# A decoder's experts' stage: the last attention's key and value weights are split at the head of the experts' stage instead of during routing, and the second expert's second weights are requested early

## The chip, the cores and the metric

The kernel runs on one core of one Trainium2 chip. The metric is device time in microseconds (us) of that core, lower is better. The engines are called as the profile calls them: PE (TensorE matmul), PEld (TensorE weight load), DVE (VectorE), ACT (ScalarE), POOL (GpSimd), SP (SyncE, which here only issues DMAs); a q behind a name (SPq, ACTq) is that engine's sequencer issuing a DMA.

## The reference, cut to what matters

The whole is a two-layer decoder on x of 16 batches x 256 tokens x 512 channels: attention, cross-attention, a mixture of experts; then a linear attention, a cross-attention and a linear layer. The change lies in the mixture of experts and beside it:

```
logits = einsum('bsd,ed->bse', layernorm(x), gate_w) + gate_b       # 32 experts
probs  = softmax(logits over the tokens)
vals, idx = top 8 tokens of each expert and batch
merged = sum of the 8 tokens, weighted by vals                      # [16, 32, 512]
h = gelu([merged, 1] @ w1[e])      # w1: 32 x 513 x 2048
o = [h, 1] @ w2[e]                 # w2: 32 x 2049 x 512
out = scatter-add of o * vals back to the tokens
...
K = ctx_1024 @ Wk.T + bk           # keys and values of the LAST cross-attention:
V = ctx_1024 @ Wv.T                # computed beside the experts, from ctx alone
```

## The kernel before

All of it is in `expert_phase`, which has two phases one behind the other, each ended by a barrier of all engines.

**Routing** (`Phase "route"`). The 16 batches are taken in groups of four. For each batch DVE takes statistics (`stats_of`, one batch ahead), POOL a power, DVE normalizes (`apply`), PE transposes (`transposes`) and ACT copies the transposed x out (`taken`). For each group PE makes logits, DVE adds the bias (`logits_out`), ACT takes the exponentials (`exps`), DVE picks the top 8 (`choose`), and PE, ACT and DVE merge the tokens (`choice`, `merge`, `to_channels`, `merged_out`). All x is loaded at once into room that weights take later: batches 0 to 7 into `w1_s[1]`, batches 8 to 15 into `w2_s[1]` (`x_of`). The order on each engine is the order of the code; nothing is scheduled.

In the same loops the weights wk and wv of the last cross-attention (512x512 each) are split into a high part (`kv_w[.][0]`, a copy by ACT to a format with fewer bits) and a low part (`kv_w[.][1]`, the difference, by DVE). This goes in eight pieces of 128 rows (256 KB), through a stage of three pieces `kv_stage`, at the batches of `KV_AT`; SP loads a piece when the third one before it has been split (`kv_lo`).

**Experts** (`Phase "experts"`). A loop of 16 turns, two experts each (slots s = 0, 1). In a turn PE does `hidden` (w1), `keys`, `output` (w2) for slot 0 and the same for slot 1, with `values` in place of keys, and in each turn the context of one batch (`c_t`) is split too and multiplied with `kv_w`. SP requests for each turn the next context, when the one before has been split (`c_lo`), and then for each slot w1 when `hidden` has read the old one (`h_full`) and w2 when `output` has (`o_full`). w1 and w2 of an expert are 4 MB each. The weights of experts 0 and 1 are requested in routing: w1 and w2 of expert 0 behind all x, w1 of expert 1 after two merges, w2 of expert 1 behind the last merge, as its room holds x until then. At the head of this phase DVE waits for a small load (`bk_in`) ahead of `tokens(0, 0)`, on which the first `hidden` waits. A semaphore of the same name as a tile counts its loads.

In the rows below `moe_w` is any of the w1/w2 buffers, `moe_b` w1's last row, `moe_wkh`, `moe_wkl`, `moe_wvh` and `moe_wvl` the split weights, `experts_cTh` and `experts_cTl` the split context, `route_sm` the sums of the exponentials.

Of the kernel before, what the change touches and what calls it, by code (L numbers as in the profile page):

```python
# [18 lines left out]
F32R = mybir.dt.float32r  # L19
# [3 lines left out]
ALU = mybir.AluOpType  # L23
ACT = mybir.ActivationFunctionType
AX = mybir.AxisListType

P = 128
# [851 lines left out]
def expert_phase(nc, n_batch, x_in, consts, gate_w, gate_b, w1, w2, sel_d, out_d, ctxT, wk, bk, wv, keys_d, values_d):  # L879
# [9 lines left out]
    with Phase(nc, "moe") as ph:  # L889
# [7 lines left out]
        b1_s = [ph.sb(f"b1_{i}", [Q, 512]) for i in range(2)]  # L897
        kv_w = [[ph.sb(f"{n}{i}", [P, KD, D], F32R) for i in "hl"] for n in ("wk", "wv")]
        kv_lo = ph.sem("kv_lo")
        w1_in = [ph.sem(f"w1_in{i}") for i in range(2)]  # L900
# [6 lines left out]
        def load_w2(sp, e, s):  # L907
            sp.dma_start(w2_s[s][:, :, :, :], w2[e, 0:HID].rearrange("(n p q) m -> p n q m", n=Q, q=NQ)).then_inc(w2_in[s], 16)
# [4 lines left out]
        with Phase(nc, "route") as r:  # L913
# [4 lines left out]
            gb = r.sb("gb", [P, 1])  # L918
            xT = r.sb("xT", [P, G, KD, S])
            stats = r.sb("stats", [P, 2, T, 6])  # L920
            mv = r.sb("mv", [P, 2, T, 2])
# [9 lines left out]
            tokens_sb = r.sb("tokens", [P, 2, D])  # L931
            kv_stage = r.sb("kv_stage", [P, 3, D])
            kv_in = [r.sem(f"kv_in{i}") for i in range(2 * KD)]
            kv_hi = r.sem("kv_hi")


            KV_AT = (4, 5, 6, 8, 9, 10, 12, 13)
            x_ok = [r.sem(f"x_ok{n}") for n in range(n_batch)]
# [8 lines left out]
            def x_of(n):  # L947

                flat = w1_s[1][:, :, :].rearrange("p k j -> p (k j)") if n < HALF else w2_s[1][:, :, :, :].rearrange("p n q m -> p (n q m)")
                return flat[:, n % HALF * T * D:(n % HALF + 1) * T * D].rearrange("p (t d) -> p t d", t=T)  # L950

            @block.sync
            def _(sp):
# [4 lines left out]
                for n in range(1, n_batch):  # L958
                    sp.dma_start(x_of(n), x_in[n].rearrange("(t p) d -> p t d", p=P)).then_inc(x_ok[n], 16)
                def load_rows(i):  # L960
                    if i >= 3:
                        sp.wait_ge(kv_lo, i - 2)
                    sp.dma_start(kv_stage[:, i % 3, :], (wk, wv)[i // KD][i % KD * P:(i % KD + 1) * P, :]).then_inc(kv_in[i], 16)

                for i in range(3):
                    load_rows(i)
                load_w1(sp, 0, 0)
                load_w2(sp, 0, 0)
                for g in range(NG):
                    sp.wait_ge(step, N_STEP * (g + 1))  # L970
                    sp.dma_start(sel_d[g * G:(g + 1) * G].rearrange("b e s -> (b e) s"), pr[:, g, :]).then_inc(stored, 16)
                    for i in range(3 + 3 * g, min(6 + 3 * g, 2 * KD)):
                        load_rows(i)

                    if g == NG // 2:
                        sp.wait_ge(m_full, NG // 2)
                        load_w1(sp, 1, 1)
                sp.wait_ge(m_full, NG)
                load_w2(sp, 1, 1)
                sp.wait_ge(stored, 16 * NG)  # L980
# [10 lines left out]
            def _(dve):  # L991
# [44 lines left out]
                for n in range(n_batch):  # L1036
# [8 lines left out]
                    if g >= 1 and n % G == 0:  # L1045
                        merged_out(g - 1)
                    if n - 2 in KV_AT:
                        i = KV_AT.index(n - 2)
                        dve.wait_ge(kv_hi, i + 1)
                        dve.tensor_tensor(kv_w[i // KD][1][:, i % KD, :], kv_stage[:, i % 3, :], kv_w[i // KD][0][:, i % KD, :],  # L1050
                                          ALU.subtract).then_inc(kv_lo, 1)
                logits_out(NG - 1)
# [5 lines left out]
            def _(act):  # L1058
# [24 lines left out]
                for n in range(n_batch):  # L1083
# [6 lines left out]
                    if g >= 0 and n % G == 3:  # L1090
                        summed(g)
                    if n in KV_AT:
                        i = KV_AT.index(n)
                        act.wait_ge(kv_in[i], 16)
                        act.activation(kv_w[i // KD][0][:, i % KD, :], kv_stage[:, i % 3, :], ACT.Copy).then_inc(kv_hi, 1)
                exps(NG - 1)
# [71 lines left out]
        with Phase(nc, "experts") as r:  # L1168
# [12 lines left out]
            hidT = r.sb("hidT", [P, 2, NQ, P])  # L1181
            o_sb = r.sb("o_sb", [P, 2, D])
            stored = [r.sem(f"stored{i}") for i in range(2)]
            rows_in, bk_in, c_in, c_hi, c_lo, kv_full, kv_ok, k_stored, v_stored = (
# [6 lines left out]
            def _(sp):  # L1191
                sp.dma_start(rows[:, :, :], consts["rows"]).then_inc(rows_in, 16)
                sp.dma_start(bk_c[:, :], bk).then_inc(bk_in, 16)
                sp.dma_start(c_t[:, :, :], ctxT[0].rearrange("(k p) s -> p k s", p=P)).then_inc(c_in, 16)
                with sp.Fori(1, E // 2) as i:
# [14 lines left out]
            def _(pe):  # L1210
# [5 lines left out]
                pe.wait_ge(rows_in, 16)  # L1216
                pe.wait_ge(kv_lo, 2 * KD)

# [28 lines left out]
                def keys(i, half):  # L1247

                    pe.wait_ge(kv_ok, 4 * i + half + 1)
                    for j in range(2):  # L1250
# [25 lines left out]
            def _(act):  # L1276
# [3 lines left out]
                act.sem_inc(k_stored, 16)  # L1280
                act.sem_inc(v_stored, 16)
                with act.Fori(0, E // 2) as i:

# [25 lines left out]
            def _(dve):  # L1309
# [48 lines left out]

                tokens(0, 0)
                with dve.Fori(0, E // 2 - 1) as i:  # L1360
                    for s in range(2):
                        expert(i, s, False)
# [913 lines left out]
```

## Time and profile before

| | us |
|---|---|
| median of 3 runs | 3515.82 |
| lowest, highest | 3511.73, 3518.59 |
| the profiled execution, its own time | 3515.65 |
| its span, first to last instruction | 3513.9 |
| what lies around the span | 1.75 |
| routing, in the span | 1732.6 to 1826.8 |
| experts, in the span | 1827.7 to about 2520 |

The profile is of one execution. A row of the page's part 2 has 40 slices of 87.85 us each; routing is slices 20 and 21 in the main, the experts slices 21 to 29 (the first is 1).

### The profile page before, as it was taken

The page shows a single profiled execution, that of the slowest core. Times are in us where ns is not written, and L with a number is a line of the kernel's source. Part 1 is how long each engine was busy: PE and PEld are TensorE (multiplying, and loading weights), DVE is VectorE, ACT ScalarE, POOL GpSimd, SP SyncE. Part 2 cuts the span into 40 slices and gives each one's busy share as a digit, 9 for nine tenths or more (in the row PEclk, how much of TensorE's full clock was granted, in tenths as well). Part 3 has the DMA queues.
Part 4 walks back from the last instruction along what each step waited for, and adds up shares of the span by engine and source line. Part 5 has one row for each costly group of instructions (what it writes and reads, how often), then busy time and mean ns, then how long its engine had stood idle before and what let it go on. Part 6 is the DMA issues. An engine that isn't in the chain of part 4 may idle for free. (4 is left out here: it accounts for less than half of the span.)

```text
span 3513.9 us, 72200 instructions
## 1 busy us (share of the span) xinstructions
PE 3089.8 (88%) x23752; PEld 2314.2 (66%) x23768; DVE 2106.1 (60%) x5257; ACT 1400.9 (40%) x4587; POOL 1315.8 (37%) x1962
## 2 busy tenths in 40 slices
PE   6999999999996999999758777777699987988897
PEld 5888888888884777877534333333377765666664
DVE  6666666666764788788552111111266666888885
ACT  4444444444443555555331111111111116676664
POOL 2544544544541444444210000000022225777776
PEclk9999999999997999999869988888899998999998
DMA  3001001001002111111359999999711213222221
GB/s 129 19 18 36 18 18 36 18 18 36 18 19 91 45 63 48 57 62 48 126 235 419 426 425 425 425 425 425 299 60 67 70 51 108 76 73 72 77 70 40
DMA packets 151161, 456.14 MB, mean 130 GB/s; under 512 B 13332, under 2 KB 65816, under 8 KB 130616
## 3 DMA queue, kind: packets, MB, share of 16 engines
q1 hardware_dynamic: 130104, 434.33, 32.0%
q10 hardware_dynamic: 20992, 20.98, 1.7%
q8 instruction: 36, 0.59, 0.1%
q14 instruction: 29, 0.24, 0.0%
HBM read 399.69 MB, written 55.57 MB: 130 GB/s over the span
## 5 line engine op out<-in xcount | busy, mean ns | idle before, releaser
L413 POOL TENSOR_TENSOR cross_prob<-cross_prob,cross_rsum 128x128 f32<-128x128 f32 (+1 forms) x512 | 256.0, 530 | 349.3 <-DVE cross_rsum L797 349.1
L413 POOL TENSOR_TENSOR self_prob<-self_prob,self_rsum 128x128 f32<-128x128 f32 (+1 forms) x512 | 285.6, 584 | 246.1 <-DVE self_rsum L797 246.0
L1796 POOL TENSOR_TENSOR last_prob<-last_prob,last_rsum 128x256 f32<-128x256 f32 x512 | 299.1, 616 | 85.0 <-DVE last_rsum L2131 82.9
L654 ACT ACTIVATE self_prob<-self_S,self_neg_max 128x128 f32<-128x128 f32 (+1 forms) x512 | 212.0, 425 | 199.5 <-DVE self_neg_max L789 199.4
L1225 PE MATMUL experts_H<-moe_w,experts_tok 128*32 128x512 f32 x1024 | 172.5, 836 | 127.8 <-DMA moe_b<-in_L_ffn_w 116.2
L407 POOL TENSOR_TENSOR self_QK_T<-self_QK_T,self_turned 128x512 f32<-128x512 f32 x128 | 164.6, 1286 | 293.8 <-DVE self_QK_T L752 292.0
L1448 POOL MEMSET norm_minus_half<- 128x2 f32 x1 | 0.1, 100 | 692.7 <-POOLq L53 692.7
L2006 ACT ACTIVATE last_prob<-last_S,last_neg_max 128x256 f32<-128x256 f32 x512 | 237.7, 485 | 46.8 <-DVE last_neg_max L2127 44.8
L654 ACT ACTIVATE cross_prob<-cross_S,cross_neg_max 128x128 f32<-128x128 f32 (+1 forms) x512 | 210.2, 429 | 76.0 <-DVE cross_neg_max L789 75.1
L1342 DVE COPY experts_hidT<-experts_T 128x512 f32<-128x512 f32 x32 | 22.1, 692 | 341.0 <-PE experts_T L1236 341.0
L1937 PE MATMUL last_T<-last_ident,last_prob 128*128 128x128 f32 x1024 | 165.5, 285 | 54.6 <-DVE last_probT L2136 31.1
L1225 PEld LDWEIGHTS experts_H<-moe_w,experts_tok 128*32 128x32 f32 x1024 | 42.1, 146 | 237.2 <-issue 178.3
L1937 PEld LDWEIGHTS last_T<-last_ident,last_prob 128*128 128x128 f32 x1024 | 113.8, 142 | 116.9 <-DVE last_probT L2136 40.8
L2127 DVE TENSOR_REDUCE last_neg_max<-last_S 128x2 f32<-128x512 f32 x256 | 167.2, 679 | 15.8 <-PE last_S L1917 15.7
L809 DVE SCALAR_TENSOR_TENSOR self_zTl<-self_Z,self_bv_c,self_zTh 128x256 fp32r<-128x256 f32 x128 | 61.2, 478 | 181.0 <-ACT self_zTh L670 181.0
L73 PE MATMUL self_A<-self_xTh,self_wqh 128*128 128x256 f32 x512 | 151.4, 296 | 15.5 <-DVE self_V L759 10.9
L789 DVE TENSOR_REDUCE self_neg_max<-self_S 128x1 f32<-128x128 f32 (+1 forms) x512 | 153.6, 346 | 4.8 <-issue 4.2
L789 DVE TENSOR_REDUCE cross_neg_max<-cross_S 128x1 f32<-128x128 f32 (+1 forms) x512 | 153.2, 348 | 1.1
L558 PE MATMUL cross_T<-cross_ident,cross_prob 128*128 128x128 f32 x768 | 133.1, 282 | 17.6 <-ACT cross_probT L661 11.3
L73 PE MATMUL self_A<-self_xTh,self_wkh 128*128 128x256 f32 x512 | 148.0, 289 | 0.0
L670 ACT ACTIVATE self_zTh<-self_Z,self_bv_c 128x256 fp32r<-128x256 f32 x128 | 60.9, 476 | 213.8 <-PE self_Z L575 213.8
L75 PE MATMUL self_A<-self_xTh,self_wql 128*128 128x256 f32 x512 | 145.5, 284 | 0.0
(313 smaller groups left out, 9795.2 us busy)
## 6 DMA issues: line engine op xcount, KB each, us to landing
moe_w<-in_L_ffn_w SPq DMA_DIRECT2D x64, 4096.0 KB, 36.5
self_x_t<-in_x SPq DMA_DIRECT2D x16, 512.0 KB, 3.6
self_res<-in_x SPq DMA_DIRECT2D x16, 512.0 KB, 3.6
x<-self_res SPq DMA_DIRECT2D x16, 512.0 KB, 2.8
cross_x_t<-x SPq DMA_DIRECT2D x16, 512.0 KB
cross_c_t<-in_ctx SPq DMA_DIRECT2D x16, 512.0 KB, 6.3
cross_res<-x SPq DMA_DIRECT2D x16, 512.0 KB, 3.6
x<-cross_res SPq DMA_DIRECT2D x16, 512.0 KB, 2.8
```

What stands on the lines that cost most here:

```text
L73: pe.matmul(out, ah, bh, start=first, stop=False)
L75: mm = pe.matmul(out, al, bh, start=False, stop=last)
L407: pool.tensor_tensor(to, to, turned.rearrange("p a s -> p (a s)"), ALU.add).then_inc(rot_ok, 1)
L413: ins = pool.tensor_tensor(pr, pr, rsum[:, h, t:t + 1].to_broadcast([P, KQ[t]]), ALU.mult)
L558: mm = pe.transpose(TP[:, o:o + P], prob[:, h % NP, SOFF[t] + k * P:SOFF[t] + (k + 1) * P], ident[:, :])
L654: ins = act.activation(prob[:, h % NP, SOFF[t]:SOFF[t] + KQ[t]], SC[h % G][:, SOFF[t]:SOFF[t] + KQ[t]], ACT.Exp, bias=neg_max[:, h, t:t + ...
L789: ins = dve.tensor_reduce(neg_max[:, h, t:t + 1], SC[h % G][:, SOFF[t]:SOFF[t] + KQ[t]], AX.X, ALU.max, negate=True)
L1225: pe.matmul(HP[s][32 * n:32 * n + 32, :], tok[:, s, k, :], w1_s[s][:, k, n * 512:(n + 1) * 512], start=(k == 0), stop=False, tile_position ...
L1796: ins = pool.tensor_tensor(pr, pr, rsum[:, h, t:t + 1].to_broadcast([P, S]), ALU.mult)
L1937: mm = pe.transpose(TP[:, o:o + P], prob[:, h % NP, t * S + k * P:t * S + (k + 1) * P], ident[:, :])
L2006: ins = act.activation(prob[:, h % NP, t * S:(t + 1) * S], SC[h % G][:, t * S:(t + 1) * S], ACT.Exp, bias=neg_max[:, h, t:t + 1], scale=1. ...
L2127: dve.tensor_reduce(neg_max[:, h, :], SC[h % G][:, :].rearrange("p (t k) -> p t k", t=T), AX.X, ALU.max, negate=True).then_inc(max_ok, 1)
```

## The change

The split of wk and wv leaves routing. The stage `kv_stage`, `KV_AT` and the eight loads, copies and differences go from it. Batches 8 to 15 of x get room of their own, `x_late` (32 KB per partition), so w2 of expert 1 no longer shares room with x and is requested with the weights of expert 0. The split weights `kv_w` become tiles of the experts' phase, and the split is done at its head in four halves of 256 rows (512 KB) that pass through the two output tiles `k_sb` and `v_sb`: ACT copies ahead of its loop, DVE takes the differences behind the first `tokens`, SP requests half 2 and 3 when half 0 and 1 have been split, with the first context between. PE's wait for the split weights moves from ahead of its loop into `keys`.

```diff
@@ expert_phase, routing
-            kv_stage = r.sb("kv_stage", [P, 3, D])
-            KV_AT = (4, 5, 6, 8, 9, 10, 12, 13)
+            x_late = r.sb("x_late", [P, n_batch // 2 * T * D])
...
-                flat = w1_s[1]... if n < HALF else w2_s[1][:, :, :, :].rearrange("p n q m -> p (n q m)")
+                flat = w1_s[1]... if n < HALF else x_late[:, :]
...
-                for i in range(3):
-                    load_rows(i)
                 load_w1(sp, 0, 0)
                 load_w2(sp, 0, 0)
+                load_w2(sp, 1, 1)
                 for g in range(NG):
                     sp.wait_ge(step, N_STEP * (g + 1))
                     sp.dma_start(sel_d[g * G:(g + 1) * G].rearrange("b e s -> (b e) s"), pr[:, g, :]).then_inc(stored, 16)
-                    for i in range(3 + 3 * g, min(6 + 3 * g, 2 * KD)):
-                        load_rows(i)
...
-                sp.wait_ge(m_full, NG)
-                load_w2(sp, 1, 1)
...
-                    if n - 2 in KV_AT:                                   # DVE, in the loop over batches
-                        i = KV_AT.index(n - 2)
-                        dve.wait_ge(kv_hi, i + 1)
-                        dve.tensor_tensor(kv_w[i // KD][1][:, i % KD, :], kv_stage[:, i % 3, :], kv_w[i // KD][0][:, i % KD, :],
-                                          ALU.subtract).then_inc(kv_lo, 1)
...
-                    if n in KV_AT:                                       # ACT, in the loop over batches
-                        i = KV_AT.index(n)
-                        act.wait_ge(kv_in[i], 16)
-                        act.activation(kv_w[i // KD][0][:, i % KD, :], kv_stage[:, i % 3, :], ACT.Copy).then_inc(kv_hi, 1)
@@ expert_phase, experts
+            kv_w = [[r.sb(f"{n}{i}", [P, KD, D], F32R) for i in "hl"] for n in ("wk", "wv")]
+            def kv_stage(i):
+                flat = k_sb[:, :, :].rearrange("p g s -> p (g s)") if i % 2 == 0 else v_sb[:, :, :, :].rearrange("p g t c -> p (g t c)")
+                return flat.rearrange("p (k n) -> p k n", k=2)
...
-                sp.dma_start(c_t[:, :, :], ctxT[0].rearrange("(k p) s -> p k s", p=P)).then_inc(c_in, 16)
+                for i in range(4):
+                    if i >= 2:
+                        sp.wait_ge(kv_lo, i - 1)
+                    sp.dma_start(kv_stage(i), (wk, wv)[i // 2][i % 2 * S:(i % 2 + 1) * S, :].rearrange("(k p) n -> p k n", p=P)).then_inc(kv_in[i], 16)
+                    if i == 1:
+                        sp.dma_start(c_t[:, :, :], ctxT[0].rearrange("(k p) s -> p k s", p=P)).then_inc(c_in, 16)
...
-                pe.wait_ge(kv_lo, 2 * KD)
...
                 def keys(i, half):
+                    pe.wait_ge(kv_lo, 4)
...
+                for i in range(4):                                       # ACT, ahead of its loop
+                    act.wait_ge(kv_in[i], 16)
+                    act.activation(kv_half(0, i), kv_stage(i), ACT.Copy).then_inc(kv_hi, 1)
...
                 tokens(0, 0)
+                for i in range(4):                                       # DVE, ahead of its loop
+                    dve.wait_ge(kv_hi, i + 1)
+                    dve.tensor_tensor(kv_half(1, i), kv_stage(i), kv_half(0, i), ALU.subtract).then_inc(kv_lo, 1)
```

SP, which issues all these loads in order, from the last loads of x to the loop over the experts. Before (`moe_w_0` and `moe_w_1` are the buffers of slot 0 and 1; 128x8192 is w1, 128x4x2048 is w2):

```order
L959 DMA moe_w_1<-x 128x2x512 x15
L963 DMA route_kv_stage<-in_L_xattn_Wk 128x512 x3
L904 DMA moe_w_0<-in_L_ffn_w 128x8192
L905 DMA moe_b_0<-in_L_ffn_w 4x512
L908 DMA moe_w_0<-in_L_ffn_w 128x4x2048
L971 DMA sel<-route_pr 128x256
L963 DMA route_kv_stage<-in_L_xattn_Wk 128x512
...
L908 DMA moe_w_1<-in_L_ffn_w 128x4x2048
L49 UNCONDITIONAL_BRANCH
L1190 UNCONDITIONAL_BRANCH
L1192 DMA experts_rows<-in_rows 4x128
L1193 DMA experts_bk_c<-in_L_xattn_bk 128x4
L1194 DMA experts_c_t<-in_ctx 128x4x256
```

The same place of SP in the changed kernel:

```order
L952 DMA route_x_late<-x 128x2x512 x8
L902 DMA moe_w_0<-in_L_ffn_w 128x8192
L903 DMA moe_b_0<-in_L_ffn_w 4x512
L906 DMA moe_w_0<-in_L_ffn_w 128x4x2048
L906 DMA moe_w_1<-in_L_ffn_w 128x4x2048
...
L1177 DMA experts_rows<-in_rows 4x128
L1178 DMA experts_bk_c<-in_L_xattn_bk 128x4
L1182 DMA experts_k_sb<-in_L_xattn_Wk 128x2x512
L1182 DMA experts_v_sb<-in_L_xattn_Wk 128x2x512
L1184 DMA experts_c_t<-in_ctx 128x4x256
L1182 DMA experts_k_sb<-in_L_xattn_Wv 128x2x512
L1182 DMA experts_v_sb<-in_L_xattn_Wv 128x2x512
```

The 4 MB of w2 of slot 1 moved from the end of routing to behind w2 of slot 0, and four loads of half a weight stand around the first context's load, ahead of everything that the loop requests.

ACT in routing before, between the merge of the first group and the choice of the second (`exps` is L1069, `taken` L1065, a copy of the split L1095):

```order
L1081 ACTIVATE route_tokens<-route_M 128x512
L1065 ACTIVATE route_xT<-route_X 128x512 x2
L1095 ACTIVATE moe_wkh<-route_kv_stage 128x512
L1069 ACTIVATE route_pr,route_sm<-route_pr,route_nm 128x256
L1065 ACTIVATE route_xT<-route_X 128x512 x2
L1095 ACTIVATE moe_wvh<-route_kv_stage 128x512
```

The L1095 rows are gone after the change and the rest stays in its order, so the exponentials stand directly behind the copies of the transposed x. ACT at the head of the experts' phase in the changed kernel:

```order
L1274 ACTIVATE experts_wkh<-experts_k_sb 128x1024
L1274 ACTIVATE experts_wkh<-experts_v_sb 128x1024
L1274 ACTIVATE experts_wvh<-experts_k_sb 128x1024
L1274 ACTIVATE experts_wvh<-experts_v_sb 128x1024
...
L1280 ACT_TABLE_LOAD
L1280 ACTIVATE experts_cTh<-experts_c_t 128x512 x2
```

The four copies are new and stand ahead of the table load and of the context's two copies, which were ACT's first work in this phase before.

## Rows read from the trace of the kernel before

**Rows 1.** The page's row of what the DMAs moved, 40 slices.

```profile
GB/s 129 19 18 36 18 18 36 18 18 36 18 19 91 45 63 48 57 62 48 126 235 419 426 425 425 425 425 425 299 60 67 70 51 108 76 73 72 77 70 40
```

**Rows 2.** Windows: stretch, its length, busy time by engine, granted clock, DMA share, GB/s.

```profile
1836.00:1843.00 7.00, 5.61 (x36) 1.30 (x40) 1.49 (x3) 2.43 (x3) 0.00 (x0) 0.66 0.25 80
1843.00:1846.00 3.00, 3.00 (x28) 2.43 (x21) 0.00 (x0) 1.88 (x2) 0.00 (x0) 1.00 0.88 289
1846.00:2505.00 659.00, 510.72 (x3469) 252.75 (x3469) 111.36 (x217) 74.05 (x91) 0.00 (x0) 0.90 1.01 424
```

**Rows 3.** Timeline of SP's queue: start, length of the issue, what.

```profile
1732.56 0.37 SPq L954 DMA_DIRECT2D moe_w<-x  x1
1805.51 0.43 SPq L904 DMA_DIRECT2D moe_w<-in_L_ffn_w  x1
1824.33 0.38 SPq L908 DMA_DIRECT2D moe_w<-in_L_ffn_w  x1
1828.46 0.43 SPq L1194 DMA_DIRECT2D experts_c_t<-in_ctx  x1
1841.81 0.39 SPq L1197 DMA_DIRECT2D experts_c_t<-in_ctx  x1
1843.84 0.36 SPq L904 DMA_DIRECT2D moe_w<-in_L_ffn_w  x1
1851.86 0.39 SPq L908 DMA_DIRECT2D moe_w<-in_L_ffn_w  x1
```

**Rows 4.** Timeline of routing, its first two groups.

```profile
1760.71 0.16 DVE L1020 RECIPROCAL route_sm<-route_sm 128x1 f32<-128x1 f32 x1 [0.40 <-ACT route_pr L1069]
1765.22 0.68 DVE L1050 TENSOR_TENSOR moe_wkl<-route_kv_stage,moe_wkh 128x512 fp32r<-128x512 f32 x1
1776.28 1.08 ACT L1065 ACTIVATE route_xT<-route_X 128x512 f32<-128x512 f32 x2 [2.26 <-PE route_X L1112]
1779.13 1.00 DVE L1007 TENSOR_SCALAR moe_w<-moe_w,route_mv,route_rstd 128x512 f32<-128x512 f32 x2
1781.80 0.63 ACT L1095 ACTIVATE moe_wkh<-route_kv_stage 128x512 fp32r<-128x512 f32 x1 [4.44 <-DMA route_kv_stage<-in_L_xattn_Wk]
1782.96 0.16 DVE L1020 RECIPROCAL route_sm<-route_sm 128x1 f32<-128x1 f32 x1 [2.83 <-ACT route_pr L1069]
```

**Rows 5.** Timeline of the experts' head.

```profile
1837.14 0.20 DVE L1317 COPY experts_tok<-moe_merged 128x64 f32<-128x64 f32 x1 [10.35 <-DMA experts_bk_c<-in_L_xattn_bk]
1837.39 5.27 PE L1225 MATMUL experts_H<-moe_w,experts_tok 128*32 128x512 f32 x32 [11.65 <-DVE experts_tok L1317]
1839.69 1.15 ACT L1287 ACTIVATE experts_cTh<-experts_c_t 128x512 fp32r<-128x512 f32 x2
1840.35 1.29 DVE L1322 TENSOR_TENSOR experts_cTl<-experts_c_t,experts_cTh 128x512 fp32r<-128x512 f32 x2 [3.02 <-ACT experts_cTh L1287]
1843.57 0.39 PE L73 MATMUL experts_KV<-experts_cTh,moe_wkh 128*128 128x256 f32 x1
1846.56 0.65 PE L1236 MATMUL experts_T<-moe_ident,experts_hid 128*128 128x128 f32 x4
```

**Rows 6.** Operations elsewhere: a larger split, loads, a table load, logits at two clocks.

```profile
2530.51 1.91 ACT L1513 ACTIVATE norm_wkh<-norm_w_stage 128x2048 fp32r<-128x2048 f32 x1 [25.28 <-DMA norm_w_stage<-in_L_attn_Wk]
2533.73 2.28 DVE L1572 TENSOR_TENSOR norm_wkl<-norm_w_stage,norm_wkh 128x2048 fp32r<-128x2048 f32 x1
self_x_t<-in_x SPq DMA_DIRECT2D x16, 512.0 KB, 3.6
1736.77 1.29 DVE L995 BATCH_NORM_STATS2 route_stats<-moe_w 128x6 f32<-128x512 f32 x2 [8.37 <-DMA moe_w<-x]
1838.39 1.28 ACT L1287 ACT_TABLE_LOAD   x1 [13.46 <-DMA experts_c_t<-in_ctx]
1753.09 3.64 PE L1122 MATMUL route_L<-route_xT,route_gateT 128*32 128x256 f32 x32 [0.69 <-ACT route_xT L1065]
1814.31 1.90 PE L1122 MATMUL route_L<-route_xT,route_gateT 128*32 128x256 f32 x32
```

More of the change, by code:

```diff
@@ L897, in expert_phase @@
         b1_s = [ph.sb(f"b1_{i}", [Q, 512]) for i in range(2)]
-        kv_w = [[ph.sb(f"{n}{i}", [P, KD, D], F32R) for i in "hl"] for n in ("wk", "wv")]
-        kv_lo = ph.sem("kv_lo")
         w1_in = [ph.sem(f"w1_in{i}") for i in range(2)]
@@ L931, in expert_phase @@
             tokens_sb = r.sb("tokens", [P, 2, D])
-            kv_stage = r.sb("kv_stage", [P, 3, D])
-            kv_in = [r.sem(f"kv_in{i}") for i in range(2 * KD)]
-            kv_hi = r.sem("kv_hi")
-            KV_AT = (4, 5, 6, 8, 9, 10, 12, 13)
             x_ok = [r.sem(f"x_ok{n}") for n in range(n_batch)]
@@ L947, in x_of @@
             def x_of(n):
-                flat = w1_s[1][:, :, :].rearrange("p k j -> p (k j)") if n < HALF else w2_s[1][:, :, :, :].rearrange("p n q m -> p (n q m)")
+                flat = w1_s[1][:, :, :].rearrange("p k j -> p (k j)") if n < HALF else x_late[:, :]
                 return flat[:, n % HALF * T * D:(n % HALF + 1) * T * D].rearrange("p (t d) -> p t d", t=T)
@@ L959, in _ @@
                     sp.dma_start(x_of(n), x_in[n].rearrange("(t p) d -> p t d", p=P)).then_inc(x_ok[n], 16)
[L960 to L963, printed above, removed]
-                for i in range(3):
-                    load_rows(i)
                 load_w1(sp, 0, 0)
                 load_w2(sp, 0, 0)
+                load_w2(sp, 1, 1)
                 for g in range(NG):
@@ L1182, in expert_phase, with kv_half @@
             o_sb = r.sb("o_sb", [P, 2, D])
+            kv_w = [[r.sb(f"{n}{i}", [P, KD, D], F32R) for i in "hl"] for n in ("wk", "wv")]
+            kv_in = [r.sem(f"kv_in{i}") for i in range(4)]
+            kv_hi, kv_lo = r.sem("kv_hi"), r.sem("kv_lo")
+            def kv_stage(i):
+                flat = k_sb[:, :, :].rearrange("p g s -> p (g s)") if i % 2 == 0 else v_sb[:, :, :, :].rearrange("p g t c -> p (g t c)")
+                return flat.rearrange("p (k n) -> p k n", k=2)
+            def kv_half(part, i):
+                return kv_w[i // 2][part][:, i % 2 * 2:i % 2 * 2 + 2, :]
             stored = [r.sem(f"stored{i}") for i in range(2)]
```

## The prediction

> **What bounds the kernel now.** I read the page's slices first: in one stretch alone, slices 22 to 28, the DMAs move 419 to 426 GB/s, and everywhere else they move far less [rows 1]. That stretch is the experts' loop. The windows say the same from the side of the engines: from 1846 to 2505 us PE is busy 510.7 of 659 us, DVE 111, ACT 74, and the DMA share is 1.01 at 424 GB/s [rows 2]. So this stage ends when its last weights have landed, and 424 GB/s x 659 us = 279.4 MB stand between the moment at which the flow becomes dense and that end. What a change does here is read from that moment: work on an engine inside the loop is free, and each us by which the dense flow begins earlier or later moves the end by a us.
>
> When does it begin? The queue of SP has it [rows 3]: w2 of expert 1 is requested at 1824.33, at the end of routing, the context of turn 1 at 1841.81, w1 of expert 2 at 1843.84. 4.19 MB at 424 GB/s is 9.9 us, so that w2 is through at about 1836, and the window 1836 to 1843 shows 80 GB/s; from 1843 to 1846 it is 289 GB/s [rows 2], 0.87 MB, which is the context (0.52 MB) and 0.35 MB of w1. Counted back at 424 GB/s, the context began to flow at about 1843.2, 1.4 us after its request, and w1 of expert 2 at about 1845.2, 1.4 us after its own. Those 7 us of a nearly empty queue belong to a chain: the context is split (copies 1839.69, differences 1840.35 plus 1.29, to 1841.64), SP wakes and requests [rows 3, 5]. Its start hung on routing's end and on the first loads of the phase. Routing is a chain of DVE, PE and ACT, not of DMAs, but for one place below.
>
> So there are two terms: by how much routing ends earlier, and by how much the head of the experts' stage grows.
>
> **Term 1, routing.** Eight differences leave DVE, eight copies leave ACT. A difference takes 0.68 us, and the next instruction starts some 0.60 after it [rows 4], where the first of the eight stands. Which lie on the path? I followed each group of four batches from one `logits_out` to the next. First group: the one ahead of `stats_of(8)`, on which `apply(7)`, its transposes, the merge and the logits hang, counts 0.60; the next one falls into DVE's wait for the logits. The exponentials stood behind a copy on ACT, and DVE waited 0.40 for them [rows 4], of which I take 0.34 as gained. Second group: here is the large one. ACT had finished the transposed x at 1777.36 and then sat 4.44 us until 1781.80 for a piece of wk, which was behind 8 MB of weights in the queue; the exponentials were queued behind that copy. DVE wanted them at 1780.13, after `apply(9)`, and got on at 1782.96 [rows 4]: 2.83 us. Without the copy they are ready at about 1778.1, before DVE wants them, so the 2.83 go whole, and the two differences on this group's path add 1.2. Third group: one difference, 0.60; the next is hidden, since PE is behind at the two last transposes. Last group: nothing. Sum 0.94 + 4.03 + 0.60 = **5.6 us** off routing. The other edits in routing cost nothing: x_late only changes addresses, and the early 4 MB of w2 meets no load that anything in routing waits for, since all x was requested before it and the pieces of wk are gone. If that cover were missing, a wait like the 4.44 us one is the price. SP may stand at that issue; behind it are only stores that routing doesn't wait for until its end and w1 of expert 1, which was requested at 1805.51 [rows 3], after two merges.
>
> **Term 2, the head.** I count in the clock of before (the phase's first request 0.7 us ahead of the context's at 1828.46, so at 1827.74; all shifts with term 1). SP now requests rows, bk, half 0, half 1, context, and half 0 goes out when the context did, at 1828.46 [rows 3].
>
> Loads: 512 KB alone landed in 3.6 us; the first x of routing, first in a fresh phase, was requested at 1732.56 and used at 1736.77, 4.2 us [rows 3, 6]. I take 4.2 for half 0, 1.25 more for each 0.52 MB behind it at 424 GB/s, and 3.9 for a load in the middle of the chain.
>
> Copies and differences: 128x512 takes 0.63 on ACT and 0.68 on DVE [rows 4], 128x2048 takes 1.91 and 2.28 [rows 6]; on the straight line between them 128x1024 is 1.06 and 1.22.
>
> Chain: half 0 lands 1832.7, copied 1833.8, difference 1835.05; half 2 requested 1835.1, lands 1839.0. Half 1 lands 1834.0, difference 1836.3; half 3 requested 1836.4, lands 1840.3, copied 1841.4, difference 1842.6. Behind the last copy ACT loads a table (1.28, [rows 6]) to 1842.7, then the context's copies; from their start to the end of the context's differences it was 1841.64 - 1839.69 = 1.95 [rows 5], so **1844.65**, against 1841.64: +3.0 for the request of the turn 1 context. w1 of expert 2 was held until 1843.84 by `hidden` [rows 3, 5]; it is now free earlier and follows the context by 0.6 (an issue alone takes 0.4 [rows 3]). Flow: context from 1846.2 to 1847.45, w1 of expert 2 from then on, against 1845.2 before. **Term 2 is +2.3 us.** Bounds: landings of 3.6 throughout take 0.9 off it (two rounds), landings as slow as the 9 us that the load of bk needed behind a 4 MB weight (requested just ahead of 1828.46, used 1837.14 [rows 3, 5]) would add up to 10.
>
> At one place the Trainium skill bears on this. The trace hid seven of the eight small loads and showed 4.44 us of wait for one [rows 4]; the head exposes two rounds of load, copy and difference. "DMA: Bandwidth & Descriptors", in Rules for kernel authors, advises to issue a DMA early, compute, and wait on its semaphore late, so that the fixed setup cost overlaps. By that rule alone the new place is the worse one, by two landings, 7.8 us, and the sum would be above zero; by the rows those landings run while the DMA queue had been idle or busy with a weight that is now gone, so only 2.3 us of them reach the flow.
>
> PE: `hidden` of expert 0 starts when bk has landed, at about 1832 and not 1837.39, and takes 6.2 (1837.39 to 1843.57, where keys follow), to about 1838; then PE waits for the split until about 1844.8, where keys began at 1843.57 [rows 5]. `output` follows and w2 of expert 2, requested at 1851.86 before [rows 3], comes at 1853.1 or later; w1 is flowing until 1857.4, so a request until 1856.0 leaves no gap. The wait in `keys`, 32 times, is met after the first and lies in a loop that waits for weights.
>
> **Sum.** -5.6 + 2.3 = -3.3 us on the profiled execution's 3515.65 (span 3513.9 and 1.75 around it), which is 0.17 under the median of the runs, 3515.82. Forecast: **3512.4**, 0.1% faster, too little to tell: 0.2%, some 7 us, is about what a measurement of this kernel can tell from no change.
>
> **Rivals.**
>
> *A cold PE opens a gap.* Before, `hidden` ended into keys without a pause; now PE idles some 6.5 us between them. Logits at the low level took 3.64 us, 1.90 at the high one [rows 6], and the window with the idle PE had a granted clock of 0.66, the one behind it 1.00 [rows 2]. If PE falls to 1.2 GHz, keys (1843.57 to 1846.56, 3.0 us [rows 5]) need up to 2.9 more: w2 of expert 2 is requested at 1856.0, just in time. If `output` runs low too, 3 us later still, and that is a gap in the flow: sum about -0.4, 3515.3. "TensorE: Matmul & The Clock Gate", in What's actually happening, says that an idle PE is throttled and that activity releases it; the low clock at the start of `hidden` agrees. For it: the pause. Against: `hidden` itself turned from low to high on its way, so keys should.
>
> *The head is shorter.* Nothing is in the way of w1 of expert 2 but the context's split. If the loads and splits ran fast enough to be ready with `hidden` (about 1838.2), w1 would be requested 5.6 us earlier than before: -5.6 - 5.4 = -11.0, 3504.6. Against it: two full rounds in series, because the stage holds two halves, and the table load behind them. Halfway, or with PE at a higher clock in routing's merges (some 0.7 us in the second group), it passes -7.
>
> *Weights still flow at the head (slower).* If w1 of expert 1, requested 5.6 us earlier than 1805.51 but behind w2 of expert 1 in the queue, were not through when the halves are requested, they would land as bk did. All of 4 MB in front is +9.9: -3.3 + 9.9 = +6.6, 3522.3, and both rounds slow pass 3523. It decides from 3.3 us of delay (no gain) and 10.3 (slower by 0.2%). Against: the piece of wk that stood behind the first 8 MB landed at 1781.80 [rows 4], so 4 MB more are through by about 1791.7, and w1, requested at about 1799.9, by 1811.2, ten us ahead of the phase (1822.2).
>
> *No change*: the halves' landings are some 3 us longer in sum than I take, the gain is eaten: 3515.7.
>
> **How the numbers follow.** Forecast (-5.5 to -1) 0.55; no change or cold PE (-1 to +5) 0.19; between -5.5 and -7, 0.05; shorter head (past -7) 0.13; weights at the head (past +5) 0.08, of which 0.07 past +7 us. That gives faster 0.13, same 0.80, slower 0.07; the medians of three runs lay within 7 us of each other before, so I move 0.03 from the middle to faster and 0.02 to slower. Range: half of the shorter head and the slower case left out, 3506.5 to 3519.
>
> **What would show it.** The phase's first request at about 1822.2 (1827.74 less 5.6); no wait of ACT for a weight and `route_sm` not waiting in the second group; the first context's split done 16.9 us behind it, at about 1839.1; w1 of expert 2 requested at about 1839.8; the window behind it at 424 GB/s without a gap; the last weights 3.3 us earlier. It is wrong if halves land in more than 4.2 us, if the flow has a gap behind w1 of expert 2, or if the time moves in a stage outside the two, which the change doesn't touch.

## The result, and the profile after

The changed kernel takes 3508.67 us (median of 20 runs, 3505.15 to 3512.48), the kernel before 3515.96 (20 runs, 3511.73 to 3522.77). Ratio 0.9979, 95% interval 0.9973 to 0.9986: 7.3 us faster, 0.2%. Forecast were 3.3 us, 3512.4. The time is inside the stated range, but the gain is twice what the sum said, and it ends at the bound of 7 us from which the prediction spoke of faster. The later runs of the same kernel gave 3508.88 and a ratio of 0.9984 (0.9975 to 0.9994).

SP's queue after the change (start, length of the issue, what), against [rows 3]:

```profile
1732.70 0.38 SPq L947 DMA_DIRECT2D moe_w<-x  x1
1795.99 0.43 SPq L902 DMA_DIRECT2D moe_w<-in_L_ffn_w  x1
1818.38 0.27 SPq L1177 DMA_DIRECT2D experts_rows<-in_rows  x1
1819.09 0.43 SPq L1182 DMA_DIRECT2D experts_k_sb<-in_L_xattn_Wk  x1
1825.56 0.37 SPq L1182 DMA_DIRECT2D experts_k_sb<-in_L_xattn_Wv  x1
1826.95 0.37 SPq L1182 DMA_DIRECT2D experts_v_sb<-in_L_xattn_Wv  x1
1835.33 0.38 SPq L1187 DMA_DIRECT2D experts_c_t<-in_ctx  x1
1835.97 0.35 SPq L902 DMA_DIRECT2D moe_w<-in_L_ffn_w  x1
1845.59 0.39 SPq L906 DMA_DIRECT2D moe_w<-in_L_ffn_w  x1
```

Two distances carry the result. **Routing**, from its first request to that of the next phase, went from 95.2 us (1732.56 to 1827.74) to 85.7 (1732.70 to 1818.38): 9.5 us, where 5.6 were forecast (in a second profile of the same kernel it is 8.6). **The head**, from the phase's first request to the second context's, went from 14.1 to 16.95 us, and to w1 of expert 2 from 16.1 to 17.6: the forecast had 16.9 and 17.6. With the context's 1.25 us and the 1.4 us from request to flow, as the prediction counted, w1 of expert 2 flows from about 1838.0 and not from 1845.2: 7.2 us earlier by this estimate, and the medians differ by 7.3.

The flow behind it is, over the whole loop, as dense as it was (424 GB/s in both, [rows 2]); windows after the change (stretch, length, busy PE, PEld, DVE, ACT, POOL, granted clock, DMA share, GB/s):

```profile
1830.00:1834.00 4.00, 0.00 (x0) 0.00 (x0) 2.58 (x3) 3.38 (x5) 0.00 (x0) 0.50 0.03 13
1834.00:1838.00 4.00, 2.71 (x12) 2.71 (x13) 1.16 (x2) 2.23 (x3) 0.00 (x0) 0.50 0.31 91
1841.00:1850.00 9.00, 8.24 (x72) 4.57 (x76) 3.12 (x7) 0.00 (x0) 0.00 (x0) 1.00 0.95 397
1841.00:2497.00 656.00, 509.57 (x3470) 251.58 (x3471) 111.30 (x217) 74.28 (x91) 0.00 (x0) 0.90 1.01 424
```

In the first profile the next stage began 10.3 us earlier than before and the whole ended 7.0 earlier. That is scatter. The stages behind, which the change doesn't touch, took 3.3 us longer, and from the request of w1 of expert 2 to the next stage it took 677.0 us before, 674.5 after, 675.9 in a second profile of the same kernel and 676.5 in the run with w2 late, so single profiles differ by 2 us and more in the loop alone.

### The profile page after: what moved, and what is told of

It reads as the page before. It is cut to its first block and busy times, and to the rows that moved or that the text cites. A ratio compares the mean times of both kernels' runs of the same rounds, so it can differ in the third digit from the quotient of the medians.

```text
span 3506.9 us, 72220 instructions
## 1 busy us (share of the span) xinstructions
PE 3091.6 (88%) x23768; PEld 2314.5 (66%) x23768; DVE 2103.1 (60%) x5253; ACT 1398.7 (40%) x4583; POOL 1316.3 (38%) x1962
## 5 line engine op out<-in xcount | busy, mean ns | idle before, releaser
L2123 DVE TENSOR_REDUCE last_neg_max<-last_S 128x2 f32<-128x512 f32 x256 | 167.3, 680 | 16.8 <-PE last_S L1913 16.6
L1232 PE MATMUL experts_O<-moe_w,experts_hidT 128*32 128x512 f32 x1024 | 119.9, 609 | 37.8 <-DMA moe_w<-in_L_ffn_w 31.2
L558 PE MATMUL cross_T<-cross_ident,cross_prob 128*128 128x128 f32 x768 | 133.0, 282 | 17.6 <-ACT cross_probT L661 11.2
L74 PE MATMUL self_A<-self_xTl,self_wqh 128*128 128x256 f32 x512 | 145.9, 285 | 0.0
```

Source lines behind the costliest of these rows:

```text
L74: pe.matmul(out, ah, bl, start=False, stop=False)
L558: mm = pe.transpose(TP[:, o:o + P], prob[:, h % NP, SOFF[t] + k * P:SOFF[t] + (k + 1) * P], ident[:, :])
L2123: dve.tensor_reduce(neg_max[:, h, :], SC[h % G][:, :].rearrange("p (t k) -> p t k", t=T), AX.X, ALU.max, negate=True).then_inc(max_ok, 1)
```

## The experiments

All are compared with the kernel before in the same rounds, whose medians were 3515.66, 3514.58 and 3517.01 in the three groups of runs. Differences below 3 us between two medians of different groups say little.

**The change again.** No edit.

> The changed kernel once more, to see which part of the two profiles' difference repeats. In the first profile routing ended 9.4 us earlier than before, the dense flow of weights began about 6.5 us earlier, the experts' stage ended 10.3 us earlier and the whole 7.0 us earlier. If the loop over the experts and the later stages only vary from execution to execution (theory), routing's end repeats within 0.3 us, the other differences scatter by 3 us or so, and the ratio to the kernel before is again about 0.998. If the loop itself had become faster (rival), the stage takes again about 674.5 us from the request of w1 of expert 2 to the next stage's first request, against 677.0 before.

3508.88 us, ratio 0.9984 (0.9975 to 0.9994). Routing took 86.5 us, the head 17.65 to w1 of expert 2, the loop 675.9. Routing's gain and the head repeat; the loop's repeats by 1.1 us of 2.5, within the scatter. Routing's end was 0.9 us off, more than the 0.3 that I gave it: over the five profiles whose routing is that of the changed kernel (these two and three below) it lies between 85.7 and 87.7, 86.5 on average. The work is the same in all five; in the longest of them the merges took 2.6, 2.2 and 2.3 us and not 1.9, so the length of PE's instructions varies from execution to execution too.

**w2 of expert 1 late again.**

```diff
@@ SP, on the changed kernel
-                load_w2(sp, 1, 1)                    # behind load_w2(sp, 0, 0)
+                sp.wait_ge(m_full, NG)               # behind the loop over the groups
+                load_w2(sp, 1, 1)
```

> The changed kernel with w2 of expert 1 requested behind the last merge again; the rest stays. Theory (the flow begins when the chain of loads and splits at the head ends): routing ends as in the changed kernel, the halves of wk stand behind 4 MB and land some 6 us later, the context of turn 1 is requested some 6 us later: about 3514.7. Rival 1 (what counts is the bytes taken out of the stage, 9.9 us at 424 GB/s): 3518.6. Rival 2 (the early request is worth nothing): 3508.7.

3516.45 us, 1.0007 (0.9998 to 1.0016): the gain is gone. Routing took 86.1 us as in the changed kernel, so the early request does nothing for routing. The halves stood behind the 4 MB:

```profile
1813.72 0.38 SPq L906 DMA_DIRECT2D moe_w<-in_L_ffn_w  x1
1818.17 0.43 SPq L1183 DMA_DIRECT2D experts_k_sb<-in_L_xattn_Wk  x1
1827.65 1.06 ACT L1275 ACTIVATE experts_wkh<-experts_k_sb 128x1024 fp32r<-128x1024 f32 x1 [13.32 <-DMA experts_k_sb<-in_L_xattn_Wk]
1840.02 0.38 SPq L1188 DMA_DIRECT2D experts_c_t<-in_ctx  x1
```

The first half was used 9.5 us after its request instead of 4.1, and the second context was requested 22.5 us behind the phase's first request instead of 17.0: 5.5 us, of the 6 expected. The median is 7.6 above the changed kernel's (1.6 more than the theory and 2.3 less than the rival of 9.9 us), both within what two medians can be off; the rows favour the theory. It is also the prediction's slower rival in part: the 4 MB were requested 4.5 us ahead of the halves here, so some of them had flowed, and not all of the 9.9 us was in front.

**The rows of wk ahead of expert 0's weights**, on the kernel before.

```diff
@@ SP, on the kernel before
-                load_w1(sp, 0, 0)                    # ahead of the loop over the groups
-                load_w2(sp, 0, 0)
+                    if g == 0:                       # behind the second batch of rows
+                        load_w1(sp, 0, 0)
+                        load_w2(sp, 0, 0)
```

> The kernel before with one thing moved: the 8 MB of expert 0 are requested behind the second batch of rows of wk and wv, so that ACT no longer waits 4.44 us for rows; all eight copies and differences stay in routing. Theory (this wait is a large part of routing's gain): DVE's 2.83 us of wait for the exponentials go, the phase's first request comes 2.8 us earlier, 3513.1. Rival (the wait is replaced by others, or the PE clock matters more): less than 1 us.

3516.92 us, 1.0007 (0.9998 to 1.0016), a miss: nothing gained; routing took 97.3 us. The wait of 4.44 us left the second group and came back in the third, where the later rows now stood behind the weights:

```profile
1806.41 0.63 ACT L1096 ACTIVATE moe_wvh<-route_kv_stage 128x512 fp32r<-128x512 f32 x1 [4.57 <-DMA route_kv_stage<-in_L_xattn_Wv]
1807.56 0.17 DVE L1021 RECIPROCAL route_sm<-route_sm 128x1 f32<-128x1 f32 x1 [2.95 <-ACT route_pr L1070]
```

So the whole time tells nothing of the wait's worth, but the groups do. From the start of the first group's logits to the second's, the second's to the third's and the third's to the last's the kernel before took 20.1, 22.9 and 18.2 us, this run 21.5, 20.4 and 20.3: the group that lost the wait is 2.5 us shorter with a merge of 3.64 us in both, of the 2.8 that the prediction took, and the one that got it is 2.1 us longer. The run also shows three merges of 3.64 us and one of 1.92, all of the same 16 matmuls.

**The eight differences back on DVE**, on the changed kernel, without loads and copies.

```diff
@@ DVE, in routing's loop over batches
+                    if n - 2 in KV_AT:
+                        dve.wait_ge(pool_const, 2)           # POOL has filled scratch with zeros
+                        if n > 6:
+                            dve.wait_ge(again, KV_AT.index(n - 2))
+                        dve.tensor_tensor(scratch[:, 1, :], scratch[:, 0, :], scratch[:, 0, :], ALU.subtract).then_inc(again, 1)
```

> The changed kernel with eight differences of 128x512 put back on DVE in routing, at the old places, on a scratch tile (they compute nothing that is used; no loads, no copies on ACT). Own cost on the path: four of them, 0.6 us each, 2.4 us. Theory (each 0.6 us also lengthens PE's pause, and the granted clock is low in the merges): PE's pause ahead of the last transposes of a group goes back from 0.2 to 0.8 us, a merge takes 2.7 to 3.6 us instead of 1.9, and routing is 5 to 6 us longer: about 3514. Rival (only their own size): 2.4 us, 3511.1.

3516.7 us, 1.0004 (0.9995 to 1.0013), 7.8 us above the changed kernel in the same rounds and 2.7 above the theory's 3514. Routing took 91.2 us, against 85.7 to 87.7 without them: about 5 us where the four on the path are 2.4 by their own size. The rival, only their own size, 3511.1, is out. PE in the second group shows where more went. The kernel before (transposes of the third and fourth batch, merge, logits):

```profile
1787.60 1.97 PE L1112 MATMUL route_X<-moe_ident,moe_w 128*128 128x128 f32 x8 [5.45 <-DVE moe_w L1007]
1790.79 1.97 PE L1112 MATMUL route_X<-moe_ident,moe_w 128*128 128x128 f32 x8 [0.79 <-DVE moe_w L1007]
1792.68 3.64 PE L1140 MATMUL route_M<-moe_w,route_selT 128*32 128x512 f32 x16
1796.10 2.02 PE L1122 MATMUL route_L<-route_xT,route_gateT 128*32 128x256 f32 x32
```

The changed kernel:

```profile
1781.33 1.97 PE L1086 MATMUL route_X<-moe_ident,route_x_late 128*128 128x128 f32 x8 [3.40 <-DVE route_x_late L990]
1783.92 1.73 PE L1086 MATMUL route_X<-moe_ident,route_x_late 128*128 128x128 f32 x8 [0.20 <-DVE route_x_late L990]
1785.59 1.92 PE L1114 MATMUL route_M<-moe_w,route_selT 128*32 128x512 f32 x16
```

The changed kernel with the differences back:

```profile
1785.90 1.97 PE L1095 MATMUL route_X<-moe_ident,route_x_late 128*128 128x128 f32 x8 [2.53 <-DVE route_x_late L994]
1789.09 1.97 PE L1095 MATMUL route_X<-moe_ident,route_x_late 128*128 128x128 f32 x8 [0.79 <-DVE route_x_late L994]
1790.98 3.38 PE L1123 MATMUL route_M<-moe_w,route_selT 128*32 128x512 f32 x16
```

The bracket is PE's idle time ahead of the instruction. With the differences on DVE PE stands 0.8 us between the two sets of transposes, without them 0.2, and the merge of 16 matmuls takes 3.4 or 3.6 us instead of 1.9. The granted clock over 60 us, third number from the end, in the kernel before, in the changed one and here:

```profile
1752.00:1812.00 60.00, 36.98 (x244) 24.02 (x246) 41.71 (x119) 21.94 (x45) 10.07 (x11) 0.64 0.64 252
1752.00:1812.00 60.00, 37.31 (x301) 24.34 (x304) 40.06 (x119) 19.29 (x40) 9.94 (x11) 0.76 0.80 324
1752.00:1812.00 60.00, 39.82 (x262) 25.76 (x266) 43.32 (x125) 18.93 (x38) 10.42 (x12) 0.65 0.78 317
```

Which of PE's pauses tips the clock is not shown. In the third group PE has no pause between the last two sets of transposes in any of the three kernels, and its merge still took 2.7 us before, 1.9 after and 2.5 with the differences back; what differs there first is the pause ahead of that group's second batch, 3.6, 2.95 and 3.6 us.

**The same, with something for PE to do.** So far the clock as the cause is only read from the rows.

```diff
@@ PE, in routing
+            W = r.bank("W")                                  # a PSUM bank of its own
...
+                def filler(count):
+                    for i in range(count):
+                        pe.transpose(W[:, i % 4 * P:(i % 4 + 1) * P], ident[:, :], ident[:, :])
...
+                    if g >= 0 and n % G == 2:
+                        filler(8)
+                    if g >= 0 and n % G == 3:
+                        filler(2)
                     transposes(n)
...
+                filler(14)
                 choice(NG - 1)
```

> The run with the eight differences put back on DVE, with something for PE to do in its pauses: transposes of the identity into a spare bank, 8 ahead of the transposes of the third batch of a group, 2 ahead of those of the fourth, 14 ahead of the last choice. They compute nothing that is used, and PE would otherwise wait there. Theory (of the 5.1 us by which the differences lengthened routing, 2.4 are their own size on the path and 2.7 are the granted clock of PE in the merges): the merges go from 2.5 to 3.4 us to about 1.9, the last one too, and routing is some 4 us shorter than without the filler, 87 us against 91.2 from its first request to the next phase's; time about 3512. Rival (the clock is not the cause, DVE's order is): merges stay at 2.5 us and more, or get shorter without routing getting shorter; 3516.

3506.05 us, 0.9976 (0.9968 to 0.9985), 10 us below the run before it (0.28% by the two ratios). Routing took 84.3 us. PE does more work than before and finishes 7 us sooner:

```profile
1781.43 0.38 PE L1138 MATMUL route_W<-moe_ident 128*128 128x128 f32 x2
1783.47 1.09 PE L1096 MATMUL route_X<-moe_ident,route_x_late 128*128 128x128 f32 x8 [1.66 <-DVE route_x_late L995]
1784.50 1.92 PE L1124 MATMUL route_M<-moe_w,route_selT 128*32 128x512 f32 x16
...
1752.00:1812.00 60.00, 41.28 (x348) 27.68 (x340) 44.13 (x125) 19.01 (x40) 9.15 (x10) 0.87 0.77 314
```

The work of DVE and its order are the same as in the run before, all eight differences included; what was added is work for PE, and the clock went from 0.65 to 0.87. That shows that the low clock in PE's short instructions cost routing about 7 us there. The effect is larger than the 4 us I expected, since the transposes ahead of the merges also went from 1.97 to 1.09 and the last merge from 3.0 to 2.6.

**Only the last pause of routing filled**, 20 transposes ahead of the last choice of the changed kernel.

> The changed kernel with 20 transposes of the identity (unused) on PE in its pause of 3.2 us ahead of the last choice of routing. There the last merge took 3.64 us where the three before it took 1.92, and the transposes behind it 1.13 against 0.75. Theory: the pause let the clock fall, and with it filled the merge takes about 2 and routing is 2 us shorter: 3506.8. Rival: no change, 3508.8.

3505.13 us, 0.9970 (0.9959 to 0.9980). The last merge took 1.92 us against 3.64, the transposes behind it 0.75 against 1.13, and from the last group's logits to the next phase it was 10.1 us instead of 12.4: 2.3 us, where 2 were expected. The median is 3.5 us below the changed kernel's, and the rest of that is not explained by it.

**The filler on the kernel before**, nothing else.

> The kernel before with the filler on PE in routing (transposes of the identity that nothing uses: 8 ahead of a group's third batch, 2 ahead of the fourth, 14 ahead of the last choice), nothing else. It tells how much of the change's gain was the clock of PE. Theory: merges of 2.9, 3.6, 2.7 and 3.2 us go to about 1.9 each, 4.7 us, and the transposes ahead of them from 1.97 to 1.1, some 0.9 each on the path: routing some 6 us shorter, 3509. Rival (the clock gains only where the split is gone): under 2 us, 3513.

3512.65 us, 0.9987 (0.9978 to 0.9996): between the two expectations. Routing took 91.3 us against 95.2. The merge of the first group stayed at 2.9, and the wait for the rows of wk (4.78 us on ACT, 3.17 on DVE) stands, with nothing that a clock could do for it. Against the run with the differences back and the same filler (84.3) this is 7.0 us for the loads, the copies and their waits, where the two runs without filler give 4.0 (95.2 against 91.2): the terms don't simply add up.

**The filler on the changed kernel**, 20 transposes at the end.

> The changed kernel with the same filler, 20 transposes ahead of the last choice. Theory: 2.3 us in the last group as in the run with that part alone, and some 0.9 in each of the three others (transposes at the high clock): 3504. Rival: the changed kernel's own pauses were short enough, only the last group gains, 3506.5.

3503.46 us, 0.9958 (0.9945 to 0.9972), the lowest ratio of all; routing took 84.4 us. With the filler and the eight differences it was 84.3, so in these two profiles the differences cost routing nothing in sum, though each still holds DVE up by some 0.6 us; the 12 sets of transposes behind the first logits took 15.7 us in sum in the run that has them and 16.6 here. By the ratios the two runs are 0.18% apart, 6 us, by the medians themselves 2.6. What the differences cost by their own size is not settled by this.

**The head, three ways.** Four stages instead of two for the halves, the tiles of hidT and o_sb as the third and fourth:

```diff
@@ SP, at the head of the experts' phase
-                    if i >= 2:
-                        sp.wait_ge(kv_lo, i - 1)
...
```

> The changed kernel with four stages for the halves of wk and wv instead of two (the tiles for hidT and o_sb hold the third and fourth), all four requested at once. Theory (two rounds of load, copy and difference set when the context is split, and that sets when the flow begins): the second round is gone, the fourth half lands about 5 us behind the first, the context of turn 1 is requested 14.5 us behind the phase's first request instead of 17.0, and the time is 3506.3. Rival (the loads were not what the head waits for): 3508.8.

3506.29 us, 0.9970 (0.9960 to 0.9981). The second context was requested 14.6 us behind the phase's first request, as expected (14.5). That profile's routing took 87.7 us. The interval overlaps those of the changed kernel (0.9973 to 0.9986), so the shorter head shows in the rows and not surely in the time.

SP's order, w1 of slot 0 ahead of the next context:

> The changed kernel with SP's order in a turn changed: w1 of slot 0 first, then the wait for the split context and the next context. Theory: w1 of expert 2 is requested when hidden of expert 0 is done, some 10 us behind the phase's first request instead of 17.6; but w2 of expert 2 still waits for output of expert 0, which waits for the split, so the flow has a gap of 5 to 6 us behind w1 and only the rest is gained: 3508. Rival (the first request is all that counts): 8 us, 3501.

3507.84 us, 0.9979 (0.9971 to 0.9988), and the rival of 8 us is out. w1 of expert 2 was requested 9.9 us behind the phase's first request, and the flow had its hole behind it, as the theory had it:

```profile
1828.00:1840.00 12.00, 4.94 (x27) 4.16 (x20) 3.74 (x4) 6.42 (x7) 0.00 (x0) 0.60 1.03 417
1843.00:1847.00 4.00, 4.00 (x39) 1.81 (x29) 0.88 (x2) 0.00 (x0) 0.00 (x0) 1.00 0.05 15
```

Both, with the filler in routing:

> The changed kernel with all of it: the filler in routing, four stages for the halves, and w1 ahead of the next context in SP's turn. Theory: routing 4.5 us shorter; w1 of expert 2 is requested some 9 us behind the phase's first request, w2 of expert 2 some 24 us behind it, against 27.2, and the flow behind the gap begins 4 us earlier: 3500. Rival (the gap behind w1 eats the order of SP): 3502.

3503.23 us, 0.9964 (0.9950 to 0.9977); w2 of expert 2 came 25.8 us behind the phase's first request, not 24. Against the filler alone (3503.46) the head's edits are not told apart by the time. Routing has the same instructions as with the filler alone, and yet its first merge took 3.57 us here and 1.92 there: the filler does not hold the clock up in every group of every execution.

PE's order too, output of slot 0 ahead of the keys:

> The run before this one with PE's order in a turn changed too: output of slot 0 ahead of both keys, and one wait of DVE for its own four differences. Theory: output of expert 0 no longer waits for the split weights, only for ACT's gelu behind the copies; w2 of expert 2 is requested some 20.5 us behind the phase's first request, and the gap in the flow is gone: 3497. Rival (keys behind output make the later turns longer, or the flow doesn't care): 3500 or more.

3504.21 us, 0.9963 (0.9949 to 0.9977), a miss: w2 of expert 2 was requested 25.0 us behind the phase's first request, not 20.5. ACT's gelu, on which the output waits, came only 16.5 us behind that request, behind the four copies, the context's copies and two table loads. So PE had been idle for 8.3 us and ran at the low level: the output's 32 matmuls took 5.72 us, where the changed kernel needs 3.64.

```profile
1832.02 1.13 PE L1235 MATMUL experts_T<-moe_ident,experts_hid 128*128 128x128 f32 x4 [8.28 <-ACT experts_hid L1295]
1833.98 5.72 PE L1242 MATMUL experts_O<-moe_w,experts_hidT 128*32 128x512 f32 x32 [0.83 <-issue]
```

## Why the prediction was right, and where it was not

**What bounds the kernel** held. The stage of the experts ends with its last weights, and the time follows the flow's beginning to within the scatter: with w2 late the flow began 5.5 us later than in the changed kernel, and no gain over the kernel before was left that the medians could tell.

**Term 2, the head, +2.3,** held in its parts, and its sum too (w1 of expert 2 requested 17.6 us behind the phase's first request): two landings lie bare at the head, and yet the requests of the second context and of w1 moved by 2.9 and 1.5 us only. Half 0 was used 4.1 us after its request (4.2 taken), half 2 after 3.6 (3.9), the copy 1.06 (1.06) and the difference 1.23 (1.22):

```profile
1823.22 1.06 ACT L1274 ACTIVATE experts_wkh<-experts_k_sb 128x1024 fp32r<-128x1024 f32 x1 [7.98 <-DMA experts_k_sb<-in_L_xattn_Wk]
1824.31 1.23 DVE L1355 TENSOR_TENSOR experts_wkl<-experts_k_sb,experts_wkh 128x1024 fp32r<-128x1024 f32 x1 [3.74 <-ACT experts_wkh L1274]
1829.19 1.06 ACT L1274 ACTIVATE experts_wvh<-experts_k_sb 128x1024 fp32r<-128x1024 f32 x1 [3.53 <-DMA experts_k_sb<-in_L_xattn_Wv]
1833.87 1.29 DVE L1315 TENSOR_TENSOR experts_cTl<-experts_c_t,experts_cTh 128x512 fp32r<-128x512 f32 x2 [0.72 <-ACT experts_cTh L1280]
```

**Term 1, routing, -5.6, was mis-sized**; it measured -7.5 to -9.5. The step that failed is the one that followed each group on DVE and ACT and took PE's durations as fixed ("Sum 0.94 + 4.03 + 0.60"). From one start of the logits to the next the three groups got shorter by 2.5, 6.0 and 1.5 us, each by 0.9 to 2 us more than its part of that sum, and in each the merge got shorter too (2.9 to 1.9, 3.6 to 1.9, 2.7 to 1.9). The waits behind the copies went as forecast: DVE's 0.40 and 2.83 us for the exponentials are gone. But putting the differences back cost about 5 us and not 2.4, and the filler took that back and more with DVE unchanged. What is left, 95.2 - 91.2 = 4.0 us, is the share of the copies and their wait, against 3.2 forecast, within what two profiles can be off. The prediction had 0.7 us of the clock in the second group, as a way past -7, and gave it no case of its own; it should have weighed merges of 2.9, 3.6 and 2.7 us, all for the same 16 matmuls, in the trace of before. Some of it was given back in the last group, where the merge went from 3.16 to 3.64 and the way from the logits to the next phase got 0.9 us longer.

That the time fell inside the range is in part luck. The range reached down to 3506.5 for the sake of a shorter head, which did not come; what filled that side of it was PE's clock in routing.

**The cold PE** of the rivals came, at the head: the window from 1834 to 1838 has a granted clock of 0.50, keys took 5.0 us (1835.29 to 1840.28) and not 3.0, and w2 of expert 2 was requested at 1845.59. By the estimate above w1 flowed until 1847.9, so there was no gap, as the prediction's sum said for keys alone. "TensorE: Matmul & The Clock Gate" in the Trainium skill says in What's actually happening that an idle array is throttled and activity releases it. The rows agree: 0.50 behind the 7.3 us without work at the head, and 0.87 instead of 0.65 in routing when PE's pauses were filled. The prediction applied this to the head, where it cost no time, but not to routing, where it did.

**The slower rival** (weights in front of the halves) did not happen here, and its mechanism is real: in the run with w2 late the first half took 9.5 us instead of 4.1. **The shorter head** was rightly held unlikely: with the second round of loads taken out the context was 2.4 us earlier, and the order of SP alone opened a hole in the flow.

Three readings of the prediction were off without moving the sum. The copy of the first group waited 0.3 us for its rows too, so six of the eight loads were hidden and not seven. It had w2 of expert 1 through at about 1836; the DMAs moved 424 GB/s from 1828 to 1836, 334 in the next us and 210 in the one behind it, and then nothing until 1842, so the queue stood empty for 5 us rather than 7. And 0.87 MB counted back from 1846 at 424 GB/s begin at 1843.9, not at 1843.2, so the context flowed 2.1 us behind its request; w1's 1845.2 is right.

The probabilities gave faster 0.16 with a bound at 7 us. That the gain lies at that bound is due to the mis-sized term. The medians of before differed by up to 2.4 us from group to group (3514.6 to 3517.0), so this measurement does not say on which side of 7 us the gain is.

## What to carry to other kernels

A DMA-bound stage has no use for engine time saved in its loop, but its dense flow begins at some request, and everything ahead of that request, in the stage before too, counts in full. When work leaves an engine that PE waits for, count PE's durations anew: look for the same instruction at two lengths in the trace, and at what PE did ahead of each. Moving loads to where they are waited for cost 1.5 us here (w1 of expert 2 requested 17.6 us behind the phase's first request and not 16.1) with nothing large in front of them in the queue, and 5.5 us more with 4 MB there.

## What the runs showed of the hardware

Pauses of PE of 0.8 us instead of 0.2, or of 3.6 instead of 2.95, went with 16 matmuls of 128x512 in 2.5 to 3.6 us instead of 1.9, at a mean granted clock of 0.64 to 0.65 instead of 0.76. In the run with the differences back, 10 unused transposes a group and 14 at the end brought the clock to 0.87 and took 7 us off a stage of 91, at the price of one PSUM bank. On the kernel before the same filler took 4 us off, less than the change studied, and on the changed kernel, with 20 transposes at the end, about 2 off routing and 5 off the median.
